# TensorE's step in attention with the score after the first transpose, and its loop over pairs of heads written out

**Trace summary.** The page is one execution under the profiler, slowest core; times in us unless marked ns, Lnnn a source line. Parts: engine busy times, 40 slices in busy tenths (PEclk is TensorE's granted clock), DMA queues, the critical chain, the costliest instruction groups (busy, mean ns, idle before and its releaser), DMA issues. The chain is left out here.

```text
span 4839.0 us, 106856 instructions
## 1 busy us (share of the span) xinstructions
PE 4474.0 (92%) x34800; PEld 3172.9 (66%) x34800; DVE 2773.4 (57%) x7276; ACT 2657.1 (55%) x3791; POOL 1954.1 (40%) x1813
## 2 busy tenths in 40 slices
PE   6886999999999999999999999699999997899998
PEld 5674887777778777877787788455555554344443
DVE  5663777777777777777777777322222222735443
ACT  2333888888888888888888888311111111221221
POOL 2332665566556555655565566200000000312220
PEclk9897999999999999999999999799999998899999
DMA  5768876777767777777777775311111103000000
GB/s 166 222 212 288 276 255 235 238 258 236 243 227 262 237 242 233 263 228 249 230 260 233 246 246 196 119 27 26 26 26 26 26 9 113 32 26 26 26 17 17
DMA packets 273190, 789.16 MB, mean 163 GB/s; under 512 B 85488, under 2 KB 135152, under 8 KB 198512
## 3 DMA queue, kind: packets, MB, share of 16 engines
q1 hardware_dynamic: 248976, 756.61, 47.2%
q10 hardware_dynamic: 23904, 27.66, 2.0%
HBM read 695.72 MB, written 88.47 MB: 162 GB/s over the span
## 5 line engine op out<-in xcount | busy, mean ns | idle before, releaser
L631 POOL TENSOR_TENSOR b_low<-b_probs 128x512 f16<-128x512 f32 x1536 | 1577.2, 1041 | 1031.3 <-ACT b_probs L713 1031.3
L640 DVE CUSTOM_DVE_ANT_0 b_scores<-b_s_bank,b_scores 128x512 f32<-128x512 f32 x2048 | 1409.6, 688 | 688.3 <-PE b_s_bank L801 616.6
L713 ACT ACTIVATE b_probs<-b_t_bank 128x512 f32<-128x512 f32 x2048 | 1212.2, 592 | 413.2 <-PE b_t_bank L792 413.2
L792 PE MATMUL b_t_bank<-b_ident,b_scores 128*128 128x128 f32 x8192 | 1245.6, 275 | 67.4 <-issue 67.4
L792 PEld LDWEIGHTS b_t_bank<-b_ident,b_scores 128*128 128x128 f32 x8192 | 1035.1, 142 | 226.8 <-issue 75.6
L706 ACT ACTIVATE b_scores<-b_scores,b_shift 128x1024 f32<-128x1024 f32 x1024 | 1169.5, 1142 | 19.3 <-DVE b_lifted L645 19.3
L797 PE MATMUL b_s_bank<-b_kst,b_qst 128*128 128x512 f32 x2046 | 990.5, 484 | 14.9 <-DMA b_mask<-mask 13.4
L783 PE MATMUL b_o_bank<-b_vh,b_probs 128*128 128x99 bf16 x8192 | 920.6, 211 | 1.2 <-POOL b_low L631 1.2
L784 PE MATMUL b_o_bank<-b_vh,b_low 128*128 128x66 bf16 x8192 | 868.2, 194 | 0.0
L783 PEld LDWEIGHTS b_o_bank<-b_vh,b_probs 128*128 128x128 bf16 x8192 | 644.1, 98 | 317.2 <-issue 225.5
L801 PE MATMUL b_s_bank<-b_mask,b_mask_diag 128*128 128x512 fp8e4 x2046 | 783.4, 383 | 0.0
(11 more groups left out here) (196 smaller groups left out, 3981.5 us busy)
## 6 DMA issues: line engine op xcount, KB each, us to landing
b_scores<-in_fside SPq DMA_DIRECT2D x512, 1024.0 KB, 5.0
b_qst<-q SPq DMA_DIRECT2D x128, 256.0 KB, 8.4
b_kst<-k SPq DMA_DIRECT2D x128, 256.0 KB, 9.1
q<-a_parts SPq DMA_DIRECT2D x32, 512.0 KB, 3.8
k<-a_parts SPq DMA_DIRECT2D x32, 512.0 KB, 10.4
v<-a_v_out ACTq DMA_DIRECT2D x8, 1584.0 KB, 17.6
b_vh<-v SPq DMA_DIRECT2D x32, 396.0 KB, 12.4
xada<-a_xada SPq DMA_DIRECT2D x8, 1024.0 KB, 14.2
```

The lines of the kernel that those rows point to most:

```text
L631: pool.tensor_tensor(low[par][:, c, :], probs[par][:, c, :], top[par][:, c, :], ALU.subtract).then_inc(pool_low, 1)
L640: dve.tensor_tensor_reduce(scores[w][:, cols], s_bank[c % SB][:, :], scores[w][:, cols], -1.0, 3.0e38, ALU.add, ALU.min, chunk_min[w % 2][ ...
L713: act.activation(probs[w % 2][:, c, :], t_bank[c][:, :], ACT.Copy).then_inc(copied, 1)
L792: last_turn = pe.transpose(out, source, ident[:, :])
```

**Starting point.**

| | us |
|---|---|
| time, median of 3 runs | 4835.92 (4827.08 to 4836.57) |
| the profiled execution's own time | 4840.81 |
| its span | 4839.0 |
| TensorE matmuls busy | 4474.0 (92%) |
| TensorE weight loads busy | 3172.9 (66%) |
| VectorE busy | 2773.4 (57%) |
| ScalarE busy | 2657.1 (55%) |
| GpSimd busy | 1954.1 (40%) |

**Reference program.**

```python
scores = jnp.einsum('bhqd,bhkd->bhqk', q / math.sqrt(HEAD_DIM), k)
scores = scores + attention_bias            # (2, 16, 2048, 2048) float32
scores = jnp.where(src_mask, -jnp.inf, scores.astype(jnp.float32))
probs = jax.nn.softmax(scores, axis=-1).astype(v.dtype)
ctx = jnp.einsum('bhqk,bhkd->bhqd', probs, v)
```

**Change tried.** In `step` the score's matmul moves from behind all four transposes to behind the first one, with its wait; the semaphore `transposed` is still raised by the fourth. The loop over the 14 inner pairs becomes a Python loop, so that every pair has instructions of its own, and its waits have constants.

```diff
             def step(h, i, scoring=True, turning=True, adding=True):
 
                 blocks = turn(h, i) if turning else []
-                for out, source in blocks:
+                for out, source in blocks[:1]:
+                    pe.transpose(out, source, ident[:, :])
+                if scoring:
+                    s_out, q_in, k_in, m_in = scores_ahead(h, i)
+                    pe.matmul(s_out[:, :], q_in, k_in, start=True, stop=False)
+                for out, source in blocks[1:]:
                     last_turn = pe.transpose(out, source, ident[:, :])
                 if turning:
                     last_turn.then_inc(transposed, 1)
-                if scoring:
-                    s_out, q_in, k_in, m_in = scores_ahead(h, i)
-                    pe.matmul(s_out[:, :], q_in, k_in, start=True, stop=False)
                 if adding:
                     contexts(h, i)
                 if scoring:
@@ -809,7 +811,7 @@
             for i in range(PAIR):
                 step(0, i, turning=i >= T_LAG, adding=i >= PV_LAG)
-            with pe.Fori(1, H - 1) as h:
+            for h in range(1, H - 1):
                 for i in range(PAIR):
                     step(h, i)
```

**Predicted.** The prediction took TensorE to set the pace in attention. From 4836 us it took 98 us for the loop and 80 us for the step's order, giving 4658 us; it predicted 4660 us, 4595 to 4745 us for 8 in 10.

**After the run.** New time over old: 0.9818, so faster.

| | before | after |
|---|---|---|
| time, median | 4834.96 us (4827.08 to 4836.57, 4 runs) | 4750.14 us (4743.68 to 4750.90, 4 runs) |
| ratio of after to before | | 0.9818, 95% interval 0.9807 to 0.983 |
| span of the profiled execution | 4839.0 us | 4748.1 us |
| TensorE matmuls busy | 4474.0 us | 4441.4 us |

The kernel became 85 us faster; 178 us were forecast.

What follows compares the result with a forecast made beforehand.

Steps and rivals of the forecast that it cites:

- this step: TensorE's loop over pairs: a stop of 5.1 us and slow first transposes at each turn; 14 turns of 7 us, 98 us saved.
- the window of 150 us that the prediction read: In the loop, with about one turn: 118 masks and not 125, 7 steps or 8 us lost; 127 us at most over 1,792 steps.
- the window from 600 to 750 us: Taken for the written-out first pair: 125 score masks in 150 us, 1.20 us a step, so straight code costs nothing visible.
- The step that failed: Order of TensorE's step: score after the first transpose hides weight loads under matmuls; 0.04 us a step, 80 us over 2,048 steps.
- VectorE's slack: Between a mask and the next score needing its bank: VectorE gets 0.27 us less, but waits 0.26 us a step for the mask.
- the strongest case against itself: Written-out code fetched too slowly, or the earlier score waiting for VectorE, by 0.1 us a step: about 4,943 us; slower 0.04.

**Why the prediction was wrong, and what was right in it.**

A step is TensorE's work for one chunk of 512 keys; there are 2,048 of them. A closing is VectorE's scaling and summing of the products of four tiles, once in 16 steps.

**The main cause of the measured gain: TensorE's loop over pairs costs by the turn.** The prediction put 98 us on 14 turns of 7 us, a stop of 5.1 us each and a slow restart. With the loop alone written out, in the old order, the kernel took 4740.8 us beside 4836.0 us: 95 us. With two pairs in the body, in the new order, it took 4787.1 us, between 4750.1 us without a turn and 4843.7 us with one pair in the body. The loop's cost is at its turns; away from them a step of the old order takes 1.207 us inside the loop and written out alike. The kernel before has 13 turns. A stop measured 67.4 / 13 = 5.2 us. Behind it the granted clock was 0.50, TensorE's level of 1.2 GHz, after TensorE had stood still for 5.1 us, and the first two or three steps took up to 2.34 us in place of 1.21 us until the clock was back at 1.00. Stop and restart together made a pair of 128 steps 162.0 us long on average, beside 154.7 us written out: 7.3 us a turn and 95 us for 13 turns.

The mechanism of this step was right and its size came out right, the size in part by luck. 7 us a turn was worked out from no row: the window of 150 us that the prediction read gives 8 us and more for a turn, or 127 us for the whole loop. One turn too many and 0.3 us too little for each made up for each other. And the window from 600 to 750 us, which the prediction took for a written-out stretch, lies almost wholly in the first iteration of the loop. Its conclusion held nevertheless: the written-out last pair had 124 mask matmuls, one a step, in 150 us, and with every pair written out each window had 124 or 125.

The Trainium skill, "Runtime: NRT & Kernel Launch", section "Instruction fetch mechanics", says that a taken branch to a target outside the current two-page window waits until the page has been fetched, while straight code is fetched ahead. The trace agrees in both halves: 5.2 us of stop on nothing but issue at a turn, and 124 or 125 masks in every 150 us once there is no branch. The packets of the DMA queue for instructions show the fetch too. At each of the 13 turns one of 16,384 bytes starts 2.5 to 3.0 us into the stop and ends 1.5 to 1.7 us before the first transpose; away from the turns such packets come about 10 us apart while TensorE works. Of the stop at 1410.65 to 1415.79 us, the DMA packets from 1410.6 to 1415.7 us (number, MB, share):

```profile
q8 instruction: 1, 0.02, 1.1%
```

What fills the 2.5 us before that packet and the 1.5 us behind it, the trace does not show.

**The step that failed: 0.04 us of a step, 80 us in all, from the new order.** Alone, with the loop kept, the new order took 4843.7 us beside 4836.0 us, ratio 1.0015 (1.0006 to 1.0025): 8 us slower. Two things were wrong in it.

First, the free step was mis-sized. From first transpose to first transpose, on average over the undisturbed steps from 800 to 2700 us, it takes 1.190 us in the new order and 1.207 us in the old order, each with the loop written out (nine steps in a row from 1604.58 us: 10.70 / 9 = 1.189; eight from 1600.39 us: 9.66 / 8 = 1.2075). That is 0.017 to 0.018 us a step, 35 to 38 us in all, and not 80 us. The prediction took 0.15 us that the first product's weight load had sat idle behind the score as time to win. It was not a cost. The matmul behind the score starts 0.31 to 0.32 us after it in either order: 0.32 us to the first product before, 0.31 us to the second transpose after (1601.04 to 1601.35), although that transpose's load had begun 0.20 us earlier. And the first product now starts 0.11 us after its own load (1601.57 to 1601.68), having started 0.01 us after it before. Hiding loads moved the waiting from one pair of neighbours to another; from first transpose to first product it is 0.68 us before and 0.67 us after.

Second, VectorE's slack was read as an average. The prediction set a score that comes 0.27 us earlier (it comes 0.33 us earlier) against a VectorE that waits 0.26 us a step for the mask. That idle time is not in the tile that closes a group, where VectorE has the split of the probabilities, the scaling and the sum to do on top of four scores. There the old kernel's score load already began 0.06 us after VectorE was done with the bank. The new order asks for the bank earlier and waits: at one closing the first transposes came 1.61 us apart, at the other 1.43 us, instead of 1.19 us. With the step before each, the two closings in 32 steps lose about 0.45 + 0.27 = 0.72 us, which over 64 such rounds is 46 us. The old order lost 0.06 us in 32 steps there, 4 us in all. So 42 us more are lost for 35 to 38 us won, 4 to 7 us slower; measured are 8 us with the loop and 9 us without it (4750.1 beside 4740.8 us), and 128 steps of the two traces differ by 0.46 us (155.13 beside 154.67 us), 7 us in all. The prediction named this very wait, but only as the strongest case against itself, and at 0.1 us a step; spread over all steps the waits are 0.022 us.

That these waits are the cause is shown by making the closing on VectorE lighter, with two of three parts of the context left out. It took 26 us off the kernel in the new order (4750.1 to 4724.0 us) and 3 us off the one in the old order with the loop written out (4740.8 to 4738.0 us), and with it the new order was ahead by 14 us. What kept it from being ahead by the full 35 to 38 us is a stop of VectorE, 0.5 us on issue once in eight tiles, with a step of 1.52 us where the other 31 of 32 take 1.19 us: 0.33 x 64 = 21 us. That leaves 14 to 17 us, beside the measured 14 us. In the changed kernel the same stop was hidden but for 0.18 us beside the longer sum of the closing. Writing VectorE's loop out left that stop at 0.42 us and gave 6 us. What that stop is stays open, and so the free step was seen in 31 of 32 steps, but no whole kernel ran without any such wait.

**The sum.** For the loop 98 us were forecast and 95 us measured, with the two errors that made up for each other; for the order 80 us were forecast and -8 to -9 us measured. The direction held; the time, 4750.1 us, lies 90 us above the 4660 us and above the range's end of 4745 us. The lower half of the range rested wholly on the order's term, and nothing in the rows had measured that term; the range should have gone up to the time with the loop alone, and a little beyond.

**What to carry to other kernels.**

Where an engine loops over long bodies of code, look for a stop on issue at the turn, measure one iteration with its turn against as many steps without one, so that the slow restart is counted too, and multiply by the turns that the trace shows, which are one fewer than the iterations. Done on the runs here, that gives 13 x 7.3 = 95 us, the whole of the measured gain. Check with the times of the turns which stretch a window lies in before calling it free of them. Idle time before a weight load is no time to win unless a row shows the same neighbours without it. Before an engine is made to ask for a buffer earlier, find the step in which the buffer's other user is busiest, not the average, and read there how long after the release the request comes.

**What the runs showed of the hardware.**

A turn of TensorE's loop over 128 or 256 steps stopped it for 5.0 to 5.7 us. Behind the stop the granted clock was 0.50 and two or three steps took up to 2.34 us in place of 1.21 us; together a turn cost 7.3 us on average over 128 steps and 6.4 us over 256. Within each stop one packet of 16,384 bytes came on the queue for instructions. The matmul behind a float32 score matmul of 512 columns started 0.31 to 0.32 us after it, whether it was a bf16 product whose load came 0.31 us after the score's start or a float32 transpose whose load came 0.11 us after it. VectorE stopped for 0.50 us on issue once in eight tiles with its loop and the lighter closing, and for 0.42 us with the loop written out, which also brought six stops of 0.28 us in eight tiles.
